# Pool's order in a block's second head group: masks of the turned probabilities, then q times the cosine

## The diff under test

In group 1 of each block but the first pass (`a` = 1 to 15), the wait for the shared temporary and the cosine product of q are moved from before `own_part` to behind it. The product with the sine and the sum keep their place.

```diff
@@ the queue of Pool, for s, g in steps() @@
                 if g == 1 and has(a):
                     rms_of(a, 0, q_sq, q_var, q_rms)
                     scale_trig(pool, nc.gpsimd, a, 0, q_rms, q_cs)
-                    if a:
-                        wait(pool, k_rot, a)
-                        rotate_cos(pool, nc.gpsimd, a, 0, rot_a[:, :], q_cs, q_weighted, q_part)
                 if g == 2 and has(a):
                     rms_of(a, 1, k_sq, k_var, k_rms)
                     scale_trig(pool, nc.gpsimd, a, 1, k_rms, k_cs)
...
                 if g == 1 and has(a) and a:
+                    wait(pool, k_rot, a)
+                    rotate_cos(pool, nc.gpsimd, a, 0, rot_a[:, :], q_cs, q_weighted, q_part)
                     rotate_sin(pool, nc.gpsimd, a, 0, rot_a[:, :], rot_b[:, :], q_part, q_rot)
```

## The program it belongs to

```python
q, k, v = jnp.split(hidden_states @ Wqkv, 3, axis=-1)
q, k = rmsnorm(q, q_norm_w), rmsnorm(k, k_norm_w)
# by heads of HD = 32
q, k = rope(q, cos, sin), rope(k, cos, sin)      # x*cos + turned(x)*sin
mask = (q_idx >= k_idx) & (q_idx - k_idx <= WINDOW - 1)
scores = jnp.einsum('bqhd,bkhd->bhqk', q, k) / np.sqrt(HD)
probs = jax.nn.softmax(jnp.where(mask, scores, -inf), axis=-1)
o = jnp.einsum('bhqk,bkhd->bqhd', probs, v).reshape(b, s, h)
x = layernorm(x + o @ Wo)
```

## The kernel as it stood

| | before |
|---|---|
| median of 3 runs | 1138.63 us (1137.46 to 1139.06) |
| the profiled execution, its span | 1138.86 us, 1137.0 us |
| mean granted TensorE clock | 0.966 |
| TensorE matmul busy | 1074.6 us (95% of the span) |
| VectorE, ScalarE, Pool busy | 707.5, 560.8, 387.2 us |
| all masks of `own_part` (L256), 128 of them | 97.3 us, 781 ns each |

### One profiled run, no edit

The page is one execution under the profiler, slowest core; times in us unless marked ns, Lnnn a source line. Parts: engine busy times, 40 slices in busy tenths (PEclk is TensorE's granted clock), DMA queues, the critical chain, the costliest instruction groups (busy, mean ns, idle before and its releaser), DMA issues.

```text
span 1137.0 us, 19461 instructions
## 1 busy us (share of the span) xinstructions
PE 1074.6 (95%) x7063; PEld 853.6 (75%) x7063; DVE 707.5 (62%) x1100; ACT 560.8 (49%) x1191; POOL 387.2 (34%) x529
## 2 busy tenths in 40 slices
PE   4899999999999869999899999999999999999995
PEld 3677777777777649888777777777777888888884
DVE  4887778777777741574455555556554575465465
ACT  4566666666666631332366656656653343343330
POOL 4677886787777610000011110111102221011012
PEclk8999999999999965998999999999999999999998
DMA  6111112111120014232789999999987384175132
GB/s 196 50 30 30 31 30 53 37 30 31 30 58 22 20 54 131 84 94 74 256 303 361 361 345 351 362 360 362 363 272 231 113 248 122 47 237 164 54 111 74
DMA packets 123710, 175.78 MB, mean 155 GB/s; under 512 B 10624, under 2 KB 64256, under 8 KB 123616
## 3 DMA queue, kind: packets, MB, share of 16 engines
q1 hardware_dynamic: 117936, 155.92, 42.1%
q0 software_dynamic: 5680, 18.62, 5.1%
HBM read 155.90 MB, written 18.61 MB: 153 GB/s over the span
## 4 chain that ended last, share of the span: by engine, by line
PE 55%; DVE 4%; DMA 1%; issue 1%; ACT 1%; SPq 0%; POOLq 0%; POOL 0%; DVEq 0%; ACTq 0%
PE down_ps L1362 9%; PE gate_ps L1302 3%; PE gate_ps L1303 3%; PE gate_ps L1304 3%; PE up_ps L1304 3%; PE up_ps L1303 3%; PE up_ps L1302 3%; PE down_ps L1318 3%; PE down_ps L1320 3%; PE down_ps L1319 3%; PE gate_ps L1343 3%; PE up_ps L1261 2%; PE gate_ps L1344 2%; PE gate_ps L1345 2%; PE up_ps L1343 2%; PE up_ps L1345 2%
## 5 line engine op out<-in xcount | busy, mean ns | idle before, releaser
L874 POOL DMA_INDIRECT rows<-x_dram,token_i x39 | 37.8, 970 | 364.2 <-PE gate_ps L1329 257.2
L1175 DVE TENSOR_TENSOR gu_lo<-e_raw,gu_hi 128x1408 fp32r<-128x1408 f32 x78 | 126.6, 1623 | 53.7 <-ACT gu_hi L945 53.1
L316 ACT ACTIVATE prob<-score_ps,nbias 128x256 f32<-128x256 f32 x256 | 119.8, 477 | 8.9 <-DVE nbias L412 8.6
L945 ACT CAST gu_hi<-e_raw 128x1408 fp32r<-128x1408 f32 x78 | 106.6, 1366 | 34.3 <-DMA e_raw<-in_We_gu 31.7
L256 POOL TENSOR_TENSOR probT<-probT,masks 128x256 f32<-128x256 f32 x128 | 97.3, 781 | 64.7 <-DVE probT L433 64.6
L1362 PE MATMUL down_ps<-ed_raw,y 128*128 128x512 f32 (+1 forms) x234 | 106.9, 593 | 0.6 <-ACT y L965 0.6
L1123 DVE TENSOR_TENSOR work<-work,up_ps 128x512 f32<-128x512 f32 x44 | 30.2, 687 | 115.3 <-PE up_ps L1304 111.1
L412 DVE TENSOR_REDUCE nbias<-score_ps 128x2 f32<-128x512 f32 x128 | 88.5, 691 | 4.4
L925 ACT ACTIVATE work<-gate_ps 128x512 f32<-128x512 f32 x44 | 26.3, 598 | 119.6 <-PE gate_ps L1304 119.5
L324 ACT COPY probT<-probT_ps 128x512 f32<-128x512 f32 x64 | 37.6, 587 | 91.1 <-PE probT_ps L540 91.1
L506 PE MATMUL proj_ps<-wqkv_lo,xT_hi 128*128 128x512 f32 x180 | 78.7, 437 | 0.0
(11 more groups left out here) (204 smaller groups left out, 2866.3 us busy)
## 6 DMA issues: line engine op xcount, KB each, us to landing
e_raw<-in_We_gu SPq DMA_DIRECT2D x78, 704.0 KB
ed_raw<-in_We_down SPq DMA_DIRECT2D x39, 512.0 KB
raw_ring<-in_Ws_gu SPq DMA_DIRECT2D x58, 256.0 KB
wd_raw<-in_Ws_down SPq DMA_DIRECT2D x44, 256.0 KB, 3.8
expert_rows<-rows SPq DMA_DIRECT2D x39, 256.0 KB
gu_raw<-in_Ws_gu SPq DMA_DIRECT2D x30, 256.0 KB
ed_raw<-in_We_down SPq DMA_DIRECT2D x39, 192.0 KB
xT_in<-in_xT SPq DMA_DIRECT2D x16, 256.0 KB, 2.8
```

Source lines behind the costliest of these rows:

```text
L316: nc.scalar.activation(prob[:, g % 2, h, :], score_ps[:, h, 0:2 * P], ACT.Exp, bias=nbias[:, s % 2, head:head + 1], scale=1.0, accum_out=r ...
L945: nc.scalar.copy(e_hi[:, part, :], src).then_inc(e_hi_made, 1)
L1175: nc.vector.tensor_tensor(e_lo[:, part, :], src, e_hi[:, part, :].bitcast(FP32), ALU.subtract).then_inc(e_lo_made, 1)
```

## Timing with the edit

The kernel now needs 0.55% more time.

| | before | after |
|---|---|---|
| median (14 runs each) | 1137.32 us (1133.43 to 1142.37) | 1143.87 us (1140.92 to 1149.57) |
| ratio, 95% interval | | 1.0055 (1.0040 to 1.0071) |
| the profiled execution, its span | 1138.86, 1137.0 us | 1142.55, 1140.7 us |
| mean granted TensorE clock | 0.966 | 0.963 |
| masks of `own_part` (L256), mean | 781 ns | 734 ns |

What follows compares the result with a forecast made beforehand. The prediction took TensorE to bound the attention blocks, nearly balanced with Pool. Its loss of 15 x 0.42 = 6.3 us, about 0.55%, led to 1144.6 us, in 8 of 10 cases between 1139.5 and 1147.5.

Steps and rivals of the forecast that it cites:

- idle time on Pool: Group 1, masks first: Pool waits for VectorE's copy of the turned probabilities and starts about 0.46 us later.
- TensorE's wait of about 0.42 us for the masks in group 1: Before the values' matmuls of line 556: 5.1 us in twelve blocks; would go, then be lost again at the rotated k.
- the collision of Pool's work with VectorE's subtraction: Line 462's subtraction, 1.18 us where it overlaps the masks, should collide with the second mask or cosine product instead.
- the case in which the time would have stayed the same: Masks and cosine product escape line 462, Pool regains 0.45 us, rotated k as before: 1138.5 us; chance within 0.2%: 0.17.
- the delay would meet TensorE at the rotated k without slack: Rotated k comes 0.46 us later; its load began only 0.02 us after the last projection matmul started.
- TensorE would wait in front of k: At the rotated k, TensorE gives back the 0.42 us and waits another 0.4 to 0.46 us.
- The sum: Fifteen blocks rotating q on Pool, 0.42 us lost in each: 6.3 us, about 0.55% of the whole.

## Afterwards

### Why the prediction was right, and which terms of it were off

The main cause, as forecast, is idle time on Pool. With the masks first in a block's second group of heads (group 1), Pool cannot start on them until VectorE has copied the turned probabilities, and the 0.47 us that it stands idle in addition delays everything behind it on its queue, last of all the rotated k, which TensorE turns in group 3. The cosine product, which needs nothing from VectorE's copy, had filled just that time. The way on Pool from its first instruction on q (the mean square) to the end of the rotated k went from 13.97 to 14.46 us, the block from 23.64 to 23.93 us, and the kernel from 1137.32 to 1143.87 us. With the new order but VectorE's copy moved ahead, so that Pool does not idle, the kernel took 1136.86 us and 23.48 us a block: the loss was gone. With the old order and one more instruction that delays Pool by 0.27 us, it took 1142.17 us and 23.92 us a block; so a delay of Pool costs time without the new order too, but there it reached TensorE through group 1's masks and not through k.

Point by point:

- That TensorE's wait of about 0.42 us for the masks in group 1 would go, and be given back in front of the rotated k: it went, but not all of it was given back. Before the change this wait was what set the block. Without it and without idle time on Pool, the block took 23.48 us instead of 23.64: 0.16 us were won. The masks came 1.24 us earlier on Pool's way (3.28 us behind q's mean square instead of 4.52), where 0.9 us had been forecast.
- That the collision of Pool's work with VectorE's subtraction would only move: right. The masks became 0.45 us shorter and the cosine product 0.45 us longer. So the case in which the time would have stayed the same, because the collision is gone and Pool wins back what it idles, did not come about. The GPSIMD Engine Reference of the Trainium skill says (section Key points) that Pool shares its interfaces to the on-chip memory with VectorE and contends with VectorE instructions that read two inputs there. The trace agrees: the subtraction, with two such inputs, takes 1.08 us under the cosine product and 0.69 us where Pool does nothing, and the product 1.74 us instead of 1.29.
- That the delay would meet TensorE at the rotated k without slack, and cost 0.42 us a block: too much, and this is the step that failed. TensorE loads the operand that stays in it, here k, ahead of the matmul that uses it. Before the change this load began 0.02 us behind the start of the last matmul, and that was read as no slack. But the load ran 0.21 us ahead of its own matmul (191.90 and 192.11), and once it is late, the matmul follows it after 0.03 us (195.34 and 195.37). That run-ahead of 0.18 us was the slack: 0.49 us of delay less 0.18 makes 0.31, and the blocks measured 0.29. It shows from block to block as well: 13.98 us on Pool to the end of the rotated k and 9.48 us from there to the next block's q on Pool make 23.46 us (means of eleven blocks), 0.18 us less than the block before the change. The Trainium skill's page TensorE: Matmul & The Clock Gate (section Step-by-step: what each phase is for) says that TensorE pulls such loads ahead of matmuls still in flight; the trace shows it in the 0.21 us.
- That TensorE would wait in front of k: only a part of it. 0.64 us of the wait stands earlier, in front of group 2's masks, which the same delay holds up, and 0.16 us at k. The place does not matter: with group 2's masks moved ahead on Pool, the wait for them vanished, k's grew to 0.8 us, and the kernel took 1145.17 us.
- The sum, 15 blocks at 0.42 = 6.3 us (the forecast time is 6.0 us above the 1138.63 us known then), came close to the measured 6.55 us by luck. At the measured 0.29 us, 15 blocks make 4.4 us; in the profiled execution 14 blocks lost 3.9 us. The first block lost another 1.6 us there, and the end of the attention, where the order is the same in both kernels, 1.35 us; the sum has no term for either, and what follows the attention was 3.2 us shorter. So about 4 of the 6.55 us are accounted for by the blocks, and the others rest on one execution of each kernel.

In the first block and at the end of the attention the granted clock was lower than before. From 36 to 50 us it was 0.76, a mixture of 2.4 and 1.2 GHz, against 1.00, all of it at 2.4 GHz; there, 1.08 of the 1.63 us were lost where TensorE waited for nothing. At the end it was 0.88 against 0.95, but that is not all of the 1.35 us: with the new order and no idle time on Pool this part took 27.20 us at 1.00, and with the old order and Pool delayed 26.51 us at 1.00. What brings the clock down was not settled. In the first block TensorE had stood idle for 1.64 us when its turning matmuls went from 0.66 to 1.11 us, but before the change it had stood idle for 1.47 us without that. With the old order in that block alone the clock was 1.00 there again; with the new order and no idle time on Pool it was 0.74, and with the old order and Pool delayed 0.88, one execution each. So it goes neither with the new order alone nor with the idle time alone.

### What to carry to other kernels

On an engine with one queue, an instruction that waits should stand behind one that is ready: moving an urgent piece of work to the front only helps if its input is already there, so compare the time at which the input lands with the time at which the queue gets to it. Where a loop is bound by a way through another engine, removing a wait on the first engine moves the wait along the same way; follow that way to its last product and measure its length from block to block. Where two ways run nearly level, removing the wait on the longer one wins no more than the distance to the other, here 23.64 - 23.46 = 0.18 of the 0.42 us. Before calling a hand-over free of slack, look at the operand's load and at its matmul: the distance between them is slack too.

### What the runs showed that had not been expected

A wait list can point at the wrong place: in the changed kernel 6.9 us of waiting in front of the values' matmuls, in 12 blocks, could be removed whole, and the kernel became no faster (1145.17 us against 1143.87). In the kernel before, the 5.1 us on the same line of the list did stand at what set the block, and still only 0.16 of the 0.42 us a block could be won there. Pool's hand-over from one of its instructions to a dependent one costs about 0.14 us (the scaled cosine ends at 202.66, its product starts at 202.80), and an instruction without that dependence between them hides it: a copy of 0.53 us put between them lengthened Pool's way by 0.27 us only.
